# A four-layer graph network: four gather slots in the second layer, its first node stage in one sweep, and the last node stage inside the last edge stage

**Profiler page.** One profiled execution on the slowest core, in us unless ns is written; L12 is line 12 of the kernel. 1 busy time (PEld: TensorE's weight loads), 2 busy tenths in 40 slices (PEclk: granted clock), 3 DMA queues, 4 the chain that ended last, 5 costly groups with the idle time before them and its releaser, 6 DMA issues.

```text
span 4360.9 us, 64519 instructions
## 1 busy us (share of the span) xinstructions
PE 2809.7 (64%) x19184; PEld 2226.4 (51%) x19184; DVE 1762.3 (40%) x4651; ACT 893.8 (20%) x1063; POOL 2538.1 (58%) x2590
## 2 busy tenths in 40 slices
PE   3688888888766667667667668999953333333334
PEld 2566666666645666666666543444443333333333
DVE  6444444444456666666666550000032222222223
ACT  2222222222234233333333240000031111111111
POOL 2677777777735666766666620000057777777774
PEclk7888888888877777777777769999975555555556
DMA  2444444444327988888898937667423333333333
GB/s 78 122 105 105 111 105 106 105 109 105 97 73 144 208 214 218 223 208 215 221 209 215 212 104 244 224 203 231 149 76 102 101 102 102 106 101 102 101 102 95
DMA packets 713905, 627.24 MB, mean 144 GB/s; under 512 B 437441, under 2 KB 632548, under 8 KB 706050
## 3 DMA queue, kind: packets, MB, share of 16 engines
q1 hardware_dynamic: 598706, 443.78, 38.4%
q0 software_dynamic: 79968, 163.93, 14.9%
q10 hardware_dynamic: 35184, 18.96, 1.5%
HBM read 406.23 MB, written 123.87 MB: 122 GB/s over the span
## 4 chain that ended last, share of the span: by engine, by line
PE 22%; POOL 16%; DMA 14%; issue 11%; DVE 4%; ACT 1%; POOLq 0%; DVEq 0%; ACTq 0%; PEldq 0%
POOL GA L652 16%; DMA GA<-table,idx 13%; PE PS L1715 11%; PE PS L1478 4%; PE PS L1624 4%; DVE POOLED L1392 2%; PE PS L1744 1%; PE PS L1443 1%; PE PS L1463 0%; DVE POOLED L1269 0%; DMA parts<-POOLED 0%; PE PS L1457 0%; PE PS L1444 0%; DVE POOLED L1331 0%; ACT POOLED L888 0%
## 5 line engine op out<-in xcount | busy, mean ns | idle before, releaser
L652 POOL DMA_INDIRECT GA<-table,idx x1666 | 1587.6, 953 | 646.0 <-issue 602.6
L1478 PE MATMUL PS<-OH,POOLED 128*128 128x64 f32 x3332 | 588.8, 350 | 705.4 <-ACT POOLED L952 704.9
L652 POOL DMA_INDIRECT GA<-src_table,idx x833 | 791.6, 950 | 291.2 <-issue 260.8
L1478 PEld LDWEIGHTS PS<-OH,POOLED 128*128 128x128 f32 x3332 | 562.9, 263 | 728.0 <-ACT POOLED L952 712.4
L862 ACT ACTIVATE H<-PS 128x1344 f16<-128x1344 f32 x357 | 362.2, 1040 | 777.6 <-PE PS L1624 776.7
L1624 PE MATMUL PS<-POOLED,HLO 128*128 128x154 f16 (+5 forms) x5831 | 497.5, 255 | 35.8 <-ACT H L862 27.9
L1478 PE MATMUL PS<-OH,GA 128*128 128x64 f32 x1666 | 295.3, 350 | 338.6 <-DMA GA<-table,idx 337.3
L642 POOL TENSOR_TENSOR ln_root<-ln_var,neg_half 128x7 f32<-128x7 f32 x35 | 57.0, 1629 | 749.3 <-DVE ln_var L986 749.1
L1715 PE MATMUL PS<-POOLED 128*128 128x512 f16 (+1 forms) x2340 | 480.0, 369 | 10.5 <-DMA POOLED<-parts 10.5
L1624 PEld LDWEIGHTS PS<-POOLED,HLO 128*128 128x128 f16 x5831 | 461.2, 116 | 46.2 <-ACT H L862 36.2
L1478 PEld LDWEIGHTS PS<-OH,GA 128*128 128x128 f32 x1666 | 280.5, 262 | 352.5 <-issue 330.5
(11 more groups left out here) (201 smaller groups left out, 2842.4 us busy)
## 6 DMA issues: line engine op xcount, KB each, us to landing
edge_counts<-HT SPq DMA_DIRECT2D x60, 1568.0 KB
POOLED<-edge_counts SPq DMA_DIRECT2D x60, 896.0 KB, 4.5
POOLED<-edge_counts SPq DMA_DIRECT2D x60, 672.0 KB, 3.9
POOLED<-in_edge_attr SPq DMA_DIRECT2D x119, 256.0 KB
GA<-table,idx POOLq DMA_INDIRECT x1666
POOLED<-in_dst_rows SPq DMA_DIRECT2D x118, 224.0 KB, 3.7
POOLED<-in_edge_attr_t SPq DMA_DIRECT2D x118, 224.0 KB
POOLED<-in_edge_attr SPq DMA_DIRECT2D x118, 192.0 KB
```

What stands on the lines that cost most here:

```text
L652: pool.indirect_dma_start(out=GA[b][:, g, :], out_offset=None, in_=table, in_offset=bass.IndirectOffsetOnAxis(ap=idx[b][:, g:g + 1], axis= ...
L1478: last = mm(agg, rows[:, g, :], OH[b][:, g, :], start=(g == 0), stop=(g == TG - 1))
```

**Old kernel.**

| | before |
|---|---|
| time, median of 3 runs | 4363.16 us |
| time of the profiled execution | 4362.67 us |
| its span | 4360.9 us |
| TensorE matmul busy | 2809.7 us (64%) |
| GpSimd busy | 2538.1 us (58%) |
| VectorE busy | 1762.3 us (40%) |
| ScalarE busy | 893.8 us (20%) |
| first gather of `edges1` issued at | 1337.46 us |
| last operation of VectorE on the result issued at | 4355.14 us |

**Computes.**

```python
h = relu(layernorm(x));  x = x + L0(h)   # edge MLP, mean over edges, node MLP, layernorm
h = relu(layernorm(x));  x = x + L1(h)   # sum of h[src] * norm, @ W, relu
h = relu(layernorm(x));  x = x + L2(h)   # normed sum over the edges the other way, node MLP
h = relu(layernorm(x));  x = x + L3(h)   # as below

def L3(x):
    msg  = silu(x[src] + edge_attr)
    aggr = segment_sum(msg, dst) / maximum(cnt, 1)
    h = x + aggr
    return x + silu(h @ W1 + b1) @ W2 + b2
```

**Patch.**

`edges1` gets four slots for its gathers: two more index tiles, and the tiles `A3` as two more row tiles; a gather waits for the group four before it. The two sweeps between the first and the second layer become one, with lags up to 8; the table is staged in two buffers, and the inverted counts are computed before the first edge stage's last group. The last node stage moves into the last edge stage: `over_groups` takes stages that are emitted between its groups, once the sorted edges of a chunk are all done (with 42 nodes of slack, held by a lower bound on the window), and splits its loop there. The bias of the last layer, which GpSimd added to `X` after its gathers, is put into the product on TensorE. The path for edges outside the windows goes before the last edge stage. The diff, cut:

```diff
+SLACK_NODES = 42
+CHUNK_GROUP = [-(-((k + 1) * CN + SLACK_NODES) * E // (N * GE)) for k in range(NCH - 1)]
+CHUNK_PAIR = [-(-g // 2) - 1 for g in CHUNK_GROUP]
+LAG_IN, LAG_HIDDEN, LAG_ACT, LAG_OUT = 1, 2, 3, 4
+CHUNK_LAST = [2 * t + 2 for t in CHUNK_PAIR]
...
+        idx4, GA4 = idx + pair("idx_more", [LANES, TG], I32), GA + A3
...
+        table_stage1 = [table_stage, A3[1]]
...
-        def over_groups(eng, body):
-
-            last = GROUPS // 2 - 1
+        def over_groups(eng, body, *between):
+
+
+            last, first = GROUPS // 2 - 1, 1
             for c in range(2):
                 body(At(c, c, 0, c))
-            with eng.Fori(1, last) as t:
-                for b in range(2):
-                    body(At(2 * t + b, b, t, None))
+            after = sorted((CHUNK_PAIR[k] + lag, k, i) for i, (lag, _) in enumerate(between) for k in range(NCH - 1)
+                           if CHUNK_PAIR[k] + lag < last)
+            for t_after, k, i in after + [(last - 1, None, None)]:
+                if first <= t_after:
+                    with eng.Fori(first, t_after + 1) as t:
+                        for b in range(2):
+                            body(At(2 * t + b, b, t, None))
+                    first = t_after + 1
+                if k is not None:
+                    between[i][1](k, k % 2, lambda n, k=k: k >= n)
             for c in range(2 * last, GROUPS):
                 body(At(c, c % 2, c // 2, c))
+            for lag, stage in between:
+                for k in range(NCH - 1):
+                    if CHUNK_PAIR[k] + lag >= last:
+                        stage(k, k % 2, lambda n, k=k: k >= n)
+            for lag, stage in between:
+                stage(NCH - 1, (NCH - 1) % 2, lambda n: NCH - 1 >= n)
...
-            sp.wait_ge(acc_done[0], 1)
+            sp.wait_ge(e0["x1_win"], GROUPS)
+            sp.wait_ge(e0["onehot_t"], GROUPS)
 
             def counts1(k, b, had):
                 if had(2):
@@ -494,12 +526,11 @@
                 for i in range(2):
                     sp.dma_start(counts[b][i], stats[i:i + 1, k * CN:(k + 1) * CN].to_broadcast([F, CN])
...
-            over_chunks(sp, (0, counts1))
 
             def table1_out(k, b, had):
                 sp.wait_ge(ln_c["applied"], k + 1)
-                sp.dma_start(node_rows(table1, k), table_stage[:, :, :]).then_inc(n1c["stored"], 16)
-            over_chunks(sp, (0, table1_out))
+                sp.dma_start(node_rows(table1, k), table_stage1[b][:, :, :]).then_inc(tables_stored[b], 16)
+            over_chunks(sp, (0, counts1), (7, table1_out))
...
-            pool.wait_ge(n1c["stored"], 16 * NCH)
-            gather(e1["idx"], table1, e1["agg"])
+            table1_is_stored(pool)
+            def gather1(a):
+                pool.wait_ge(e1["idx"], a.c + 1)
+                if a.had(4):
+                    pool.wait_ge(e1["agg"], a.c - 3)
+                part_from_waits(pool)
+                for g in range(TG):
+                    pool.indirect_dma_start(out=GA4[a.r][:, g, :], out_offset=None, in_=table1,
+                                            in_offset=bass.IndirectOffsetOnAxis(ap=idx4[a.r][:, g:g + 1], axis=0)
+                                            ).then_inc(gathered4[a.r], 16)
+            over_fours(pool, gather1)
...
             pool.wait_ge(n3["stored"], 16 * NCH)
+            gather_general(x3, table3)
             gather(e3["idx"], table3, e3["msg_in"])
-            gather_general(x3, table3)
-
-
-            def bias4(k, b, had):
-                add_row(k, r_sb2, n4["b_added"])
-            pool.wait_ge(n3["h_added"], NCH)
-            over_chunks(pool, (0, bias4))
...
-                    act.wait_ge(n1c["stored"], 16 * k)
-                normalize(n1c, lambda j: tile_of(X, k, j), lambda j: table_stage[:, j, :], ACT.Relu, k, b)
+                if had(2):
+                    act.wait_ge(n1c["turn"], k - 1)
+                    act.wait_ge(tables_stored[b], 32 * SLOT_CHUNKS[b] + 16 * (k // 2))
+                normalize(n1c, lambda j: tile_of(X, k, j), lambda j: table_stage1[b][:, j, :], ACT.Relu, k, b)
 
             def self_loop1(k, b, had):
                 act.wait_ge(n1c["turn"], k + 1)
-                fn(chunk_t(ACC, k), tiles(4), ACT.Copy).then_inc(n1c["acc"], 1)
-            over_chunks(act, (0, apply1), (2, apply_table1), (3, self_loop1))
+                fn(chunk_t(ACC, k), tiles(2), ACT.Copy).then_inc(n1c["acc"], 1)
+            over_chunks(act, (8, self_loop1), (1, act1), (3, apply1), (6, apply_table1))
 
 
             def copy_counts(a):
...
 
...
-            v.tensor_copy(low_row[:, :], LOW_ROW).then_inc(low_copied, 1)
+            v.tensor_tensor(low_row[:, :], LOW_ROW, least_low[:, :], ALU.max).then_inc(low_copied, 1)
...
+            def invert_counts():
+                dve.wait_ge(hs["added"], GROUPS)
+                ch.link(v.tensor_scalar(hist[:, 0, :], hist[:, 3, :], -1.0, None, ALU.add))
+                ch.link(v.tensor_scalar(hist[:, 1, :], hist[:, 0, :], 1e-8, None, ALU.add))
+                ch.link(v.reciprocal(hist[:, 1, :], hist[:, 1, :]))
+                ch.link(v.tensor_scalar(hist[:, 2, :], hist[:, 0, :], 1.0, None, ALU.max))
+                v.reciprocal(hist[:, 2, :], hist[:, 2, :]).then_inc(st["counted"], 1)
+
             def edges0(a):
                 b, c = a.b, a.c
+                if a.known == LAST:
+                    invert_counts()
                 if a.has(2):
                     dve.wait_ge(gathered[b], 16 * TG * (a.t + 1))
                     source_indices(e0["idx"], c + 2, b)
...
                 dve.wait_ge(n1a["mm3"], k + 1)
                 v.tensor_tensor(chunk(H, k), chunk(H, k), tiles(4), ALU.add).then_inc(n1a["y"], 1)
-            over_chunks(dve, (0, agg1), (1, residual1))
...
-
-            dve.wait_ge(n1a["y"], NCH)
-            dve.wait_ge(beta_added, 1)
-            dve.wait_ge(st["done"], 1)
-
             def statistics1(k, b, had):
+                dve.wait_ge(n1a["y"], k + 1)
                 statistics(n1b, lambda j: tile_of(H, k, j), k, b, had)
 
...
+                        (4, x1_sum))
 
 
             dve.wait_ge(n1c["acc"], NCH)
-            for b in range(2):
-                source_indices(e1["idx"], b, b)
+            def source_indices4(c, r):
+                v.tensor_copy(idx4[r][:, :], of_group(srcI, c)).then_inc(e1["idx"], 1)
+
+            for r in range(4):
+                source_indices4(r, r)
 
             def keyed(c, b, later):
                 if later:
...
                 b, c, other = a.b, a.c, 1 - a.b
                 add_degrees(c)
-                if a.had(1) and a.has(1):
-                    dve.wait_ge(gathered[other], 16 * TG * (PASS[other] + a.t + b))
-                    source_indices(e1["idx"], c + 1, other)
+                if a.had(1) and a.has(3):
+                    free = (a.r + 3) % 4
+                    dve.wait_ge(gathered4[free], 16 * TG * (PASS4[free] + a.u + (a.r > 0)))
+                    source_indices4(c + 3, free)
                 if a.has(2):
                     keyed(c + 2, b, True)
                 if a.had(1):
                     add_window(e1, c - 1, a.had(2), AGG1)
...
+            general_path(dve, general3, x3)
+            for b in range(2):
+                source_indices(e3["idx"], b, b)
 
             def hh4(k, b, had):
+                if k == NCH - 1:
+                    add_window(e3, GROUPS - 1, True)
+                    dve.wait_ge(e3["added"], GROUPS)
+                else:
+                    dve.wait_ge(e3["added"], CHUNK_LAST[k])
                 dve.wait_ge(counts4_in[b], slot_count(k, 1))
                 if had(1):
                     dve.wait_ge(n4["mm"], k)
...
                 dve.wait_ge(n4["mm2"], k + 1)
-                dve.wait_ge(n4["b_added"], k + 1)
                 v.tensor_tensor(chunk(X, k), chunk(X, k), tiles(2), ALU.add).then_inc(n4["out"], 1)
             dve.wait_ge(n3["ht"], NCH)
             dve.wait_ge(n3["h_added"], NCH)
-            over_chunks(dve, (0, hh4), (2, x4_sum))
+            over_groups(dve, edges3, (LAG_IN, hh4), (LAG_OUT, x4_sum))
 
 
         @block.tensor
...
                     pe.wait_ge(n1a["act"], k)
+                if had(LAG_TURN1):
+                    pe.wait_ge(n1c["acc"], k - LAG_TURN1 + 1)
                 wide(2, w_uh[:, :], chunk_t(HT, k), True, False)
...
                     pe.wait_ge(n1a["y"], k)
                 per_tile(4, t_stage, w_u2[:, :]).then_inc(n1a["mm3"], 1)
-            over_chunks(pe, (1, update1), (0, messages1), (1, output1))
 
             def turn1(k, b, had):
                 pe.wait_ge(ln_c["applied"], k + 1)
                 if had(1):
                     pe.wait_ge(n1c["acc"], k)
-                turn(4, table_stage).then_inc(n1c["turn"], 1)
-            pe.wait_ge(st["copied"], 1)
-            over_chunks(pe, (0, turn1))
+                turn(2, table_stage1[b]).then_inc(n1c["turn"], 1)
```

(111 more changed lines are left out.)

**Effect.** The edit saved 1.5% of the run time.

The changed kernel takes 4297.79 us (median of 4 runs, 4291.17 to 4303.80), the kernel before on the same chip 4363.71 us: a ratio of 0.9847 (95% interval 0.9828 to 0.9865), 66 us faster. The profiled execution took 4303.80 us, with a span of 4302.1 us; the profile of before had a span of 4360.9 us, so the two traces differ by 58.8 us.

A forecast was written before the change was run, and what follows sets the result against it. The prediction took GpSimd's own gather pace to bound the second layer's edge stage once four slots removed its wait; 75, 25 and 38 us sum to 138 us less, giving 4226 us, between 4195 and 4270 us.

The forecast's parts named there:

- The edge stage of the second layer: Second layer's gathers: four slots remove GpSimd's wait for a slot; 833 gathers at 0.09 us less give 75 us.
- a wait of GpSimd: Second layer's edge stage: TensorE waits 6.19 us for rows, aggregates in 3.24 us; GpSimd goes on after a 2.14 us gap.
- GpSimd's own pace: Limit expected in the second layer's edge stage with four slots: 1.28 us per gather, as in the last edge stage, against 1.37.
- the DMA engines' share of 0.88: Counterargument in the second layer's edge stage: DMA engines may be the true limit; part of the slower case, chance 0.03.
- The node stage between the layers: From 1213 to 1336 us: one sweep overlaps later chunks' MLP with earlier chunks' norms, 25 us less.
- VectorE's fixed work: Between the layers: VectorE's work for both sweeps stays, about 65 us, with a fill and drain over eight lags.
- The end: After the last gathers: bias on TensorE and six chunks done earlier leave one chunk's chain, about 20 us: 38 us less.
- The fear that the inserted stages and split loops would hold up the last edge stage: Last edge stage's gathers held up 5 us at some 12 places; part of the slower case, about 4385 us, chance 0.03.

**Why the prediction was wrong.**

**The edge stage of the second layer: forecast 75 us less, measured 15 us less.** The prediction read a wait of GpSimd, which issues the gathers, for a free slot; the wait is there. It concluded that with four slots GpSimd's own pace would be the limit, worth 0.09 us for each of 833 gathers. The step that failed is this conclusion: it put the other work on the DMA engines at nothing in the sum. The main cause of the outcome is the DMA transpose of the counts, which shares one queue with their store. With the transposes left out the stage's gathers span 1039 us in place of 1114 us, and with plain copies of the same bytes in their place 1039 us as well.

In the kernel before, this queue issued nothing for 7.4 us of a turn of 19.5 us, but that was no room to gain: most of it was the transfer of the store, whose packets ran until 5.1 us after its issue. After the change the idle time was gone, and a transpose that was issued right behind the store landed after 18.4 us in place of 11.8 us (medians), since its packets began when the store's were all but done and then took 11.8 us in place of 8.6 us. A pair of groups went from 19.3 to 18.8 us, the gathers of the stage took 30 us less, and 15 us were given back behind the last gather (164.3 us to the third layer in place of 149.1): the last store of counts was issued 41 us after it, in place of 18 us. Without the transposes that tail is 147.7 us.

The prediction did name the DMA engines' share of 0.88 as what spoke against it, with a small chance and no term in the sum, and this fear pointed the right way. A high share alone is not the limit: at 0.91 with plain copies the stage ran at GpSimd's pace. Whether the changed kernel, at 1.11, is held by the time of the DMA engines or by the order of its one queue was not shown.

**What more slots could gain was misread.** The wait for the slot came with the transposes. With no transposes a two-slot wait costs 1.4 us, with plain copies in their place 1.1 us (146.5 against 147.6 us faster than the kernel before). So the slots treat a symptom: without transposes the stage's gathers span 105 us less than in the kernel before (1144.5 to 1039.4 us), and the same with two slots as with four (1039.9 us). That this is more than the 75 us forecast has its reason in GpSimd's pace, 1.246 us for a gather where nothing waits, not the 1.28 us that the forecast took from the last edge stage.

**The node stage between the layers: forecast 25 us less, measured 4.8 us less.** That the MLP would overlap the norms was right, and VectorE's fixed work was counted (65 us estimated, 68.3 us busy before). The term that failed is that this work stays as it is. In one sweep a copy of 0.17 us on VectorE, right behind GpSimd's roots, runs beside GpSimd's multiplication by gamma and lasts 2.04 us; seven of them take 12.0 us where they took 3.0 us. VectorE's busy time in the stage rose from 68.3 to 79.0 us with nearly the same operations (269 and 274); its idle time before results of the roots rose less, from 7.7 to 10.8 us. With that multiplication cut to a seventh the stage took 104.6 us in place of 116.8 us, 17 us below the kernel before, and VectorE was busy for 67.3 us: that is some 12 of the missing 20 us. What holds the other 8 us was not taken apart.

The Trainium skill, in "SBUF — State Buffer", section "Who interferes with whom", says that VectorE in its two-port modes contends with GpSimd for a shared pair of ports, that whoever issues first holds it for a whole instruction while the other one blocks, and that a VectorE operation with two SBUF inputs contends with a GpSimd instruction that reads SBUF. The traces agree for the copy (2.04 us beside an operation of 2.07 us, 0.42 us beside one of 0.45 us), though they do not show in which mode it ran. They agree in kind for the last message of the kernel before, which has two SBUF inputs: 11.54 us while GpSimd added the bias, 1.09 us without it. There the block outlasted one instruction, for GpSimd's seven additions, from 4295.28 us on, took 14.22 us together and the message began after the first of them.

**The end: forecast 38 us less, measured 40.0 us less.** One chunk behind the last message instead of seven, and no bias on GpSimd. The fear that the inserted stages and split loops would hold up the last edge stage did not come true: its gathers span 1069.7 us, against 1068.9 us.

So of 138 us forecast, two terms of 100 us together brought 20 us, one of 38 us brought 40 us, and the time of 4297.79 us lies above the range, which ended at 4270 us.

**What to carry to other kernels.**

Before more buffers are given to a wait, find out what makes the awaited thing late. An engine's queue that issues nothing for a while is not yet room to gain: here 7.4 us of a turn of 19.5 us looked free and were mostly the transfer of a store. The first turns of the stage, which had no such pause and took 19.8 to 20.7 us, showed that before the change was made. Merging two sweeps sets operations of two engines side by side that ran apart before: count the pairs that will now run at the same moment, not the busy time alone. Work that the last edge stage's idle engines can take in slack saves the time that it took behind that stage: 40 us here, together with the bias that left GpSimd.

**What the runs showed of the hardware.**

A DMA transpose of 1568 KB, issued some 7 us behind the store of the last turn, took 12.1 us beside gathers, which is 133 GB/s (1,605,632 bytes). Issued within 1 us of that store it took 18.4 us beside gathers (median of the changed kernel), but 12.7 and 13.8 us at the end of the changed kernel's stage (2474.03 to 2486.77 and 2459.69 to 2473.50), when all gathers had been issued. Seven plain copies of the same bytes in pieces of 256 bytes took 10.8 us and slowed nothing, at a higher rate over the stage (236 against 218 GB/s).

The DMA share of the profile, a sum of packet times, did not tell alone what was left: 0.91 with the copies was no limit. From 1500 to 2400 us the packets of the hardware queue that carries transposes and stores took 70.0% of the 16 engines' time for 150.7 MB before the change and 88.9% for 152.4 MB after it, so nearly the same bytes were in flight for longer (packets, MB, share; before, then after):

```profile
q1 hardware_dynamic: 302254, 150.73, 70.0%
```

```profile
q1 hardware_dynamic: 308727, 152.39, 88.9%
```

Why the transpose's packets stretch so beside the gathers was not shown.

The Trainium skill, in "DMA: Bandwidth & Descriptors", section "Latency and other measured facts", gives a DMA transpose with a non-contiguous middle dimension 261 GB/s; by that figure this one would take 6.2 us, an estimate. No run here shows that rate: each transpose of the counts ran beside gathers or right behind a store, and the shortest took 11.2 us; the measured times decide.
